# An adaLN transformer block on one Trainium2 core: its beginning laid out in another order

## The chip, the core and the metric

One core of one Trainium2 chip runs the whole block in one launch. TensorE (PE in the profile) multiplies, VectorE (DVE), ScalarE (ACT) and GpSimd (POOL) work on tiles in the on-chip memory, SyncE (SP) issues most of the transfers, and ACT and POOL issue some as well. The metric is the device time of one execution in microseconds.

## What is computed

`x` is 2 x 2048 x 256, `c` is 2 x 256, all in 32-bit floats. The block normalises and modulates `x`, runs causal attention with 16 heads of width 16, whose scores are scaled by a factor that depends on the distance between two positions, and then a mixture of eight experts in which each expert picks its own 512 tokens. The part below is the one that the change touches, up to the projections.

```
mod = (silu(c) @ wmod).reshape(2, 6, 1, 256)
sa, ca, ga, sb, cb, gb = mod[:, 0] ... mod[:, 5]
ga = (2 * (ga >= 0) - 1) * max(|ga|, 0.25)          # gb in the same way
h = layernorm(x) * (1 + ca) + sa
q, k, v = h @ Wq, h @ Wk, h @ Wv
R_hat = (1 + exp(v_h)) / (1 + exp(v_h - w_h * |i - j|))     # one factor for each head and distance
x = x + ga * (attention(q, k, v, R_hat) @ Wo + bo)
h = layernorm(x) * (1 + cb) + sb
x = x + gb * mixture(h)
```

## The kernel before

The kernel is written out by hand for each engine: every engine runs its own list of instructions from top to bottom, and the lists meet at semaphores (`wait_ge`). Nothing is scheduled by a tool, so an instruction that waits holds up all that stands behind it on its engine. A queue of transfers is worked off in the order in which its engine issued it.

The stage that the change touches is the beginning. The 4096 tokens are 32 tiles of 128. Eight groups `g` of four tiles (512 tokens) go through a pipeline:

- DVE takes mean and variance of each tile (`norm_group`, L425, eight tiles at a time, as `x` comes in four parts of 1 MB), ACT takes the root (`deviation`, L351), DVE divides and scales (`normed_tiles(g)`, L436).
- PE turns the group (`transpose_group(g)`, L554, eight transposes), ACT modulates one half out of PSUM into `ht` (L387) and DVE the other (`transposed(g)`, L448). The factors for it, `modt`, come from eight small products of `silu(c)` with the first 512 columns of `wmod` (L537).
- PE projects: four units `u` = 4g to 4g+3 for queries and keys (L579, three PSUM banks in turn) and then the values (L592). In what follows, proj(g) is the first product of group g at L579.
- Each unit is split into three bfloat16 parts: ACT casts (`split`, L366), DVE subtracts (`remainder(u)`, L456), ACT casts (`second`, L378), POOL subtracts (L319), SP stores to `q_split` or `k_split` (L279). Unit u may start on PE when `remainder(u-3)` has read its bank (L577).

Beside this stream run two other jobs. The gates and the shift and scale of the second norm are needed in every partition, so `silu(c)` is copied 128 times into `silu_bc` (L416), PE multiplies it with the last 1024 columns of `wmod` in four pieces (`mod_rows`, L542, two per batch, after the values of groups 1 to 4), and DVE makes the gates and the gated output weights of them (`gate_rows`, L474). The distance table `dist` is counted out by POOL (L299), clipped by DVE (`distances`, L418), put through an exponential by ACT (L363) and inverted by DVE (`factors`, L466, after group 1); SP stores it at unit 16 (L269).

Groups 6 and 7 are mixed with the first scores of the attention (`Opening`, L822). What follows, the attention over 16 heads and the mixture, is the same list in both kernels.

The first transfers stand on three queues. SP: part 0 of `x`, the three weights, parts 1 to 3 of `x`. ACT: `c`, the first 512 columns of `wmod`, the two distance vectors, the rest of `wmod`, `bo`. POOL: the identity, then the constants and five small loads.

Of the kernel before, what the change touches and what calls it, by code (L numbers as in the profile page):

```python
# [23 lines left out]
P = 128  # L24
B, N, D = 2, 2048, 256
H = 16
HD = D // H
# [25 lines left out]
def adaln_block(nc, x, c_t, wmod, wq, wk, wv, wo, bo, dist_w, dist_v, gate_t, ln_w, ln_b,  # L53
                fc1_t, b1, fc2_t, b2, consts, out):
    ctx = ExitStack()
    with ctx:
# [15 lines left out]
        inverse = dram("inverse", (H, TOK), F32)  # L72

# [119 lines left out]
        with ExitStack() as st, nc.Block() as block:  # L193
            sem = lambda name: st.enter_context(nc.semaphore(name))
            ld_x = [sem(f"ld_x{i}") for i in range(4)]
# [4 lines left out]
            bc_mm, gates_done = sem("bc_mm"), sem("gates_done")  # L200
# [10 lines left out]
            psum_rows = pbank[2][:, :].rearrange("p (i d) -> p i d", i=2)  # L211
# [14 lines left out]
            silu_bc = region_p[:, 0:KC * B * P].rearrange("p (k b m) -> p k b m", k=KC, b=B)  # L226
# [6 lines left out]
            gtmp = region_p[:, 1536:2048].rearrange("p (i d) -> p i d", i=2)  # L233
            XQ = NT // 4
# [18 lines left out]
            def _(sp):  # L253
                def load_x(i):
                    sp.dma_start(xs[:, i * XQ:(i + 1) * XQ, :],
                                 x[i * XQ * P:(i + 1) * XQ * P, :].rearrange("(t p) d -> p t d", p=P)).then_inc(ld_x[i], 16)

                load_x(0)
                for i, w in enumerate((wq, wk, wv)):
                    sp.dma_start(w_sb[:, i, :, :], w.rearrange("(k p) m -> p k m", p=P)).then_inc(ld_w, 16)  # L260
                for i in range(1, 4):
                    load_x(i)
# [3 lines left out]
                for u in range(4 * NG):  # L266
# [5 lines left out]
                    if u == 4 * (NG // B) + 1:  # L272

                        for i in range(SPLITS):
                            sp.wait_ge(st_split[i], 16 * 4 * (NG // B) // SPLITS)
                        sp.wait_ge(st_dist, 64)
                    sp.wait_ge(part3, u + 1)
# [16 lines left out]
            def _(pool):  # L294
                pool.dma_start(ident[:, :], consts[:, C_ID:C_ID + P]).then_inc(ld_ident, 16)
                for c in range(4):
                    if c:
                        pool.wait_ge(dist_iota, c)
                    nc.gpsimd.iota(dist[32 * c:32 * c + 32, :], [[-1, DQ]], base=N - 1 - c * DQ, channel_multiplier=0,  # L299
                                   allow_small_or_imprecise_dtypes=True).then_inc(dist_iota, 1)  # L300
                pool.dma_start(const_f, consts).then_inc(ld_rest, 16)
# [6 lines left out]
                pool.wait_ge(dist_iota, 4)  # L308
                nc.gpsimd.tensor_copy(bconst[:, :], const_f).then_inc(consts_done, 1)
                nc.gpsimd.memset(vblock[:, :, :, :], 0.0).then_inc(vblock_set, 1)  # L310
                pool.wait_ge(vblock_set, 1)
                nc.gpsimd.memset(vblock[:, :, :, HD:HD + 1], 1.0).then_inc(vblock_set, 1)
# [13 lines left out]
            def evacuate(act, split, second, opening, g):  # L326
                for i in range(4):
                    u = 4 * g + i
                    split(u)
                    if i >= 1:  # L330
                        second(u - 1)
                    if i < 3:
# [8 lines left out]
            def _(act):  # L341
# [5 lines left out]
                act.dma_start(wmod_sb[:, :, 2 * D:], wmod_v[:, :, 2 * D:]).then_inc(ld_rows, 16)  # L347
                act.dma_start(bo_sb[:, :], bass.AP(tensor=bo.tensor, offset=bo.offset, ap=[[0, P], [1, D]])).then_inc(ld_bo, 16)
                act.wait_ge(ld_c, 16)
                nc.scalar.activation(cs[:, 1, :, :], cs[:, 0, :, :], ACT.Exp, scale=-1.0).then_inc(silu_exp, 1)  # L350
                def deviation(i):  # L351
                    act.wait_ge(var_done, i + 1)
                    nc.scalar.activation(rstd[:, i * XQ:(i + 1) * XQ], rstd[:, i * XQ:(i + 1) * XQ],
                                         ACT.Sqrt).then_inc(sqrt_done, 1)

                deviation(0)

                def distance_exps():

                    act.wait_ge(ld_dist, 32)  # L360
                    nc.scalar.activation(dw_sb[:, 2:3], dw_sb[:, 1:2], ACT.Exp).then_inc(dist_exp, 1)
                    act.wait_ge(dist_iota, 5)
                    nc.scalar.activation(dist, dist, ACT.Exp, bias=dw_sb[:, 1:2], scale=dw_sb[:, 3:4]).then_inc(dist_exp, 1)  # L363

# [19 lines left out]
                for g in range(NG):  # L384
# [5 lines left out]
                    if g == 0:  # L390
                        deviation(1)
                        distance_exps()
                    if g >= 1:
                        evacuate(act, split, second, opening, g - 1)
                    if g in (1, 3):
                        deviation((g + 3) // 2)
# [1376 lines left out]
```

## Time and profile before

| | us |
|---|---|
| median of three runs (1529.26 to 1531.57) | 1530.48 |
| the profiled execution | 1522.02 |
| its span, first to last instruction | 1520.2 |
| first product on PE (L537) | 10.90 |
| proj(0) | 20.15 |
| proj(2) | 52.57 |
| proj(6), first scores right behind it | 102.66 |

PE is busy for 1420.9 us of the span, DVE 1201.0, ACT 1063.6, POOL 929.0. An instruction group's row in the timeline gives its start, its length and, in brackets, how long the engine had stood idle before it and who released it. A product that starts while the one before it is still draining overlaps it by 0.16 to 0.17 us in these rows, so the pace of PE is read from start to start.

### The profile page before, as it was taken

What the parts mean: (1) busy time and instruction counts of PE and PEld (TensorE: products, weight loads), DVE (VectorE), ACT (ScalarE), POOL (GpSimd) and SP (SyncE); (2) the same over time, 40 slices, a digit from 0 to 9 for tenths busy, and PEclk for the clock granted to TensorE, in tenths of its full rate; (3) what the DMA queues carried; (4) which work ended last, traced back from release to release, by engine and by line L of the source; (5) the groups of instructions that cost most, each with busy time, mean ns of one, the idle gap of its engine ahead of it and who ended that gap; (6) DMA issues with size and microseconds to landing.
All of it is one profiled execution on the core that took longest, in us unless ns stands there. A gap on an engine that the chain in (4) does not pass through costs nothing. (4 is left out here: it accounts for less than half of the span.)

```text
span 1520.2 us, 43944 instructions
## 1 busy us (share of the span) xinstructions
PE 1420.9 (93%) x16184; PEld 1133.2 (75%) x16342; DVE 1201.0 (79%) x3701; ACT 1063.6 (70%) x2294; POOL 929.0 (61%) x1542
## 2 busy tenths in 40 slices
PE   6999999999999999999999999999997658999997
PEld 4556888888888888888888888888875546676675
DVE  6659999999999999999999999999976696223221
ACT  3447888888888888888988889888874761212211
POOL 3338778877787777887787877878783002234222
PEclk9999999999999999999999999999998858999999
DMA  7364121222212222122221221212235334335431
GB/s 238 105 182 141 43 62 35 65 53 71 62 36 67 56 64 62 36 71 87 58 61 36 76 63 48 62 36 77 89 130 144 99 105 147 94 94 138 116 80 21
DMA packets 95416, 125.81 MB, mean 83 GB/s; under 512 B 25456, under 2 KB 77056, under 8 KB 93152
## 3 DMA queue, kind: packets, MB, share of 16 engines
q1 hardware_dynamic: 87434, 111.95, 24.5%
q0 software_dynamic: 6464, 9.29, 3.3%
q8 instruction: 129, 2.11, 0.6%
q10 hardware_dynamic: 1302, 1.74, 0.3%
q14 instruction: 87, 0.71, 0.1%
HBM read 92.78 MB, written 30.15 MB: 81 GB/s over the span
## 5 line engine op out<-in xcount | busy, mean ns | idle before, releaser
L897 PE MATMUL pbank<-region_s 128*128 128x384 bf16 (+3 forms) x1122 | 349.6, 344 | 8.6 <-issue 4.7
L911 PE MATMUL pbank<-ident,region_x 128*128 128x128 f32 x2048 | 329.4, 273 | 7.6 <-issue 4.9
L911 PE MATMUL pbank<-ident,region_a 128*128 128x128 f32 x2048 | 328.7, 274 | 4.5
L1020 POOL TENSOR_SCALAR region_x<-region_x,maxima 128x1664 f32<-128x1664 f32 (+3 forms) x128 | 202.3, 1581 | 175.1 <-ACT region_x L957 171.9
L911 PEld LDWEIGHTS pbank<-ident,region_a 128*128 128x128 f32 x2048 | 254.9, 141 | 41.8 <-ACT region_c L952 10.2
L988 DVE CUSTOM_DVE_ANT_0 region_x<-pbank,region_t,maxima 128x512 f32<-128x512 f32 (+1 forms) x416 | 269.2, 699 | 16.6 <-remote 16.6
L911 PEld LDWEIGHTS pbank<-ident,region_x 128*128 128x128 f32 x2048 | 252.1, 141 | 28.7 <-ACT region_o L952 6.5
L952 ACT ACTIVATE region_p<-pbank 128x512 f32<-128x512 f32 x384 | 224.1, 608 | 67.5 <-PE pbank L911 67.4
L952 ACT ACTIVATE region_o<-pbank 128x512 f32<-128x512 f32 x448 | 266.5, 618 | 0.2
L957 ACT ACTIVATE region_x<-region_x 128x384 f32<-128x384 f32 (+1 forms) x512 | 246.7, 508 | 0.0
L988 DVE CUSTOM_DVE_ANT_0 region_a<-pbank,region_t,maxima 128x512 f32<-128x512 f32 (+1 forms) x352 | 230.6, 694 | 18.2 <-remote 17.4
L1020 POOL TENSOR_SCALAR region_a<-region_a,maxima 128x1152 f32<-128x1152 f32 (+4 forms) x160 | 193.0, 1206 | 14.9 <-POOL maxima L1009 5.5
L952 ACT ACTIVATE region_c<-pbank 128x512 f32<-128x512 f32 x256 | 148.8, 596 | 48.3 <-PE pbank L911 44.8
L1460 ACT ACTIVATE region_a<-bank,b_sb 128x512 f32<-128x512 f32 x64 | 44.0, 687 | 192.5 <-PE bank L1374 192.5
L897 PEld LDWEIGHTS pbank<-region_s 128*128 128x128 bf16 x1280 | 117.4, 98 | 59.5 <-DVE maxima L988 42.4
L1727 POOL DMA_INDIRECT result<-region_a,idx_all x32 | 50.1, 1566 | 145.8 <-DVE region_a L1684 136.2
L988 DVE CUSTOM_DVE_ANT_0 region_a<-pbank,region_t 128x384 f32<-128x384 f32 (+2 forms) x256 | 137.2, 545 | 0.0
L926 PE MATMUL pbank<-region_o,vblock 128*32 128x128 f32 x3584 | 135.3, 275 | 0.8 <-ACT region_c L952 0.8
L957 ACT ACTIVATE region_a<-region_a 128x384 f32<-128x384 f32 (+1 forms) x256 | 132.5, 518 | 0.6 <-DVE maxima L988 0.6
L1001 DVE TENSOR_SCALAR region_a<-region_a,maxima 128x384 f32<-128x384 f32 (+2 forms) x160 | 119.2, 745 | 1.1
L1710 POOL DMA_INDIRECT region_c<-normed,idx_all x32 | 31.1, 970 | 134.1 <-DVE idx_all L1627 119.1
L1374 PE MATMUL bank<-region_a,region_x 128*128 128x512 f32 x256 | 111.2, 592 | 1.6 <-issue 1.6
(220 smaller groups left out, 2417.3 us busy)
## 6 DMA issues: line engine op xcount, KB each, us to landing
region_t<-factor_rows SPq DMA_DIRECT2D x16, 1024.0 KB, 6.0
region_s<-q_split SPq DMA_DIRECT2D x256, 64.0 KB, 2.3
region_s<-k_split SPq DMA_DIRECT2D x256, 64.0 KB, 2.3
region_x<-in_fc_t SPq DMA_DIRECT2D x16, 1024.0 KB, 8.9
q_split<-region_o SPq DMA_DIRECT2D x16, 384.0 KB, 2.6
k_split<-region_t SPq DMA_DIRECT2D x16, 384.0 KB, 2.6
heads_out<-region_o SPq DMA_DIRECT2D x254, 17.0 KB
region_x<-in_x SPq DMA_DIRECT2D x4, 1024.0 KB, 15.3
```

The lines of the kernel that those rows point to most:

```text
L897: nc.tensor.matmul(score_ps[bank_of(s)][:, 0:(hi - lo) * P], stacks[:, b, 0, t * P:(t + 1) * P], stacks[:, b, 1, lo * P:hi * P], start=Tru ...
L911: last = nc.tensor.transpose(turn_ps[(h * NR + j) % TB][:, q * P:(q + 1) * P], rows[t][:, k * P:(k + 1) * P], ident[:, :])
L926: last = nc.tensor.matmul(pv_ps[VW * q:VW * (q + 1), short, :], vblock[:, b, k, :], weight(r)[:, q * P:(q + 1) * P], start=(k == 0), stop= ...
L952: nc.scalar.activation(weight(j), turn_ps[(h * NR + j) % TB][:, :], ACT.Exp).then_inc(exp_done, 1)
L957: nc.scalar.activation(row, row, ACT.Relu).then_inc(relu_act, 1)
L988: nc.vector.tensor_tensor_reduce(out=rows[t][:, lo * P:hi * P], in0=score_ps[bank_of(h * NS + j)][:, 0:(hi - lo) * P], in1=factors[:, h % ...
L1001: nc.vector.tensor_scalar(row, by_blocks, 0.0, top(n), ALU.max, ALU.subtract).then_inc(shifted, 1)
L1020: nc.gpsimd.tensor_scalar(row, row, maxima[:, 4, n:n + 1], 1.0, ALU.add, ALU.mult).then_inc(shifted_pool, 1)
L1374: last = nc.tensor.matmul(fc1_ps[f % 2][:, :], w1_sb[i][:, k, f * P:(f + 1) * P], yt[:, i, k, :], start=(k == 0), stop=(k == KC - 1))
L1460: nc.scalar.activation(hidden[:, f, :], fc1_ps[f % 2][:, :], ACT.Gelu_apprx_tanh, bias=b1_sb[:, at(e), f].rearrange("p o -> p o")).then_in ...
L1710: nc.gpsimd.indirect_dma_start(y_sb[:, i, c, :], None, normed, bass.IndirectOffsetOnAxis(ap=idx_all[:, e, c:c + 1], axis=0)).then_inc(gath ...
L1727: nc.gpsimd.indirect_dma_start(out, bass.IndirectOffsetOnAxis(ap=idx_all[:, e, c:c + 1], axis=0), o_sb[:, e % 2, c, :], None, compute_op=A ...
```

## The change

- `x` comes in five parts of 4, 4, 8, 8 and 8 tiles (`X_PART`) on SP, the last two issued after the third has landed. The three weights move from SP's queue to ACT's, behind the two distance vectors. The rest of `wmod` is issued by ACT after the first root, `bo` after the second. POOL's constants and small loads wait for the third part of `x`.
- The distance table: POOL clips it and negates the weight, ACT's two exponentials stand ahead of the first root, and DVE inverts it in quarters between the four `remainder` of group 1.
- DVE: statistics and variances are two functions; `transposed(0)` stands ahead of `normed_tiles(1)`; the order for groups 0 and 1 is written out. PE: the transposes of group 1 come after the first unit of group 0.
- The modulation rows: PE multiplies `silu(c)` itself (two columns, one for each batch) in two pieces, DVE makes the gates on two partitions (`mod_gates`), SP stores them to `mod_out` and loads them back into all 128 partitions at units 12 and 14; DVE makes the gated weights at group 5.

```diff
-                load_x(0)
-                for i, w in enumerate((wq, wk, wv)):
-                    sp.dma_start(w_sb[:, i, :, :], ...).then_inc(ld_w, 16)
-                for i in range(1, 4):
+                for i in range(3):
+                    load_x(i)
+                sp.wait_ge(ld_x[2], 16)
+                for i in range(3, 5):
                     load_x(i)
...
+                    if u == 12:
+                        sp.wait_ge(rows_done, 2)
+                        for i in range(2):
+                            sp.dma_start(mod_out[:, 2 * i:2 * i + 2, :], mod_sb[i]).then_inc(st_rows, 16)
+                    if u == 14:
+                        sp.wait_ge(st_rows, 32)
+                        for b in range(B):
+                            spread_row = lambda lo, n: bass.AP(tensor=mod_out.tensor, ..., ap=[[0, P], [1, n * D]])
+                            sp.dma_start(attn_gate[:, b, :], spread_row(0, 1)).then_inc(ld_gates, 16)
+                            sp.dma_start(gates[:, b, :, :]..., spread_row(1, 3)).then_inc(ld_gates, 16)
...
+                pool.wait_ge(dist_iota, 4)
+                nc.gpsimd.tensor_scalar(dist, dist, 0.0, 1.0, ALU.max, ALU.mult).then_inc(dist_iota, 1)
+                pool.wait_ge(ld_dist, 32)
+                nc.gpsimd.tensor_scalar(dw_sb[:, 3:4], dw_sb[:, 0:1], -1.0, 0.0, ALU.mult, ALU.add).then_inc(dist_iota, 1)
...
+                pool.wait_ge(ld_x[2], 16)
                 pool.dma_start(const_f, consts).then_inc(ld_rest, 16)
...
-                act.dma_start(wmod_sb[:, :, 2 * D:], wmod_v[:, :, 2 * D:]).then_inc(ld_rows, 16)
-                act.dma_start(bo_sb[:, :], ...).then_inc(ld_bo, 16)
+                for i, w in enumerate((wq, wk, wv)):
+                    act.dma_start(w_sb[:, i, :, :], ...).then_inc(ld_w, 16)
...
+                act.wait_ge(ld_dist, 32)
+                nc.scalar.activation(dw_sb[:, 2:3], dw_sb[:, 1:2], ACT.Exp).then_inc(dist_exp, 1)
+                act.wait_ge(dist_iota, 6)
+                nc.scalar.activation(dist, dist, ACT.Exp, bias=..., scale=...).then_inc(dist_exp, 1)
                 deviation(0)
+                act.dma_start(wmod_sb[:, :, 2 * D:], wmod_v[:, :, 2 * D:]).then_inc(ld_rows, 16)
+                deviation(1)
+                act.dma_start(bo_sb[:, :], ...).then_inc(ld_bo, 16)
...
+                def factors(part):
+                    if part == 0:
+                        dve.wait_ge(dist_exp, 2)
...
+                    quarter = dist[:, part * DQ // 4:(part + 1) * DQ // 4]
+                    step(nc.vector.reciprocal(quarter, quarter))
...
-                    if 2 <= g < 2 + 2 * B:
-                        gate_rows(g - 2)
+                        if g == 2:
+                            factors(u - 4 * g + 4)
+                    if g == 3:
+                        statistics(4)
+                        variances(4)
+                    if g in (2, 3):
+                        mod_gates(g - 2)
+                    if g == 5:
+                        gated_weights()
...
-                def mod_rows(n):
+                def mod_rows(i):
...
-                        last = nc.tensor.matmul(pbank[2][:, :], silu_bc[:, k, b, :],
+                        last = nc.tensor.matmul(pbank[2][0:B, :], cs[:, 1, k, :],
...
-                    if g + 1 < NG:
+                    if 1 <= g < NG - 1:
                         transpose_group(g + 1)
...
+                        if (g, i) == (0, 0):
+                            transpose_group(1)
...
-                    if 1 <= g < 1 + 2 * B:
+                    if g in (1, 2):
                         mod_rows(g - 1)
```

ACT's list from the load of the first columns of `wmod` to the first root (`rstd`) reads before (`region_c` holds `wmod`, `c`, the distance vectors and the normed tiles, `region_a` the weights and `ht`, `region_o` the distance table):

```order
L344 DMA region_c<-in_wmod 128x2x512
L346 DMA region_c<-in_dist_w 128x1x1
L346 DMA region_c<-in_dist_v 128x1x1
L347 DMA region_c<-in_wmod 128x2x1024
L348 DMA region_c<-in_bo 128x256
L350 ACT_TABLE_LOAD
L350 ACTIVATE region_c<-region_c 128x4
L353 ACT_TABLE_LOAD
L353 ACTIVATE rstd<-rstd 128x8
```

and now:

```order
L366 DMA region_c<-in_wmod 128x2x512
L368 DMA region_c<-in_dist_w 128x1x1
L368 DMA region_c<-in_dist_v 128x1x1
L370 DMA region_a<-in_wq 128x2x256
L370 DMA region_a<-in_wk 128x2x256
L370 DMA region_a<-in_wv 128x2x256
L372 ACT_TABLE_LOAD
L372 ACTIVATE region_c<-region_c 128x4
L379 ACTIVATE region_c<-region_c 128x1
L381 ACTIVATE region_o<-region_o,region_c 128x544
L376 ACT_TABLE_LOAD
L376 ACTIVATE rstd<-rstd 128x4
```

Two exponentials, which wait for the distance vectors, now stand between the exponential of `silu` and the table load and root of the first part.

DVE's list from the copy of `modt` on, where PE waits for `region_a` (the half of `ht` that `transposed` writes), reads before:

```order
L503 COPY modt<-pbank 128x8
L504 TENSOR_SCALAR modt<-modt 128x4
L444 TENSOR_SCALAR region_c<-region_x,moments,rstd 128x256 x4
L452 TENSOR_SCALAR region_a<-pbank,modt 128x512
L428 BN_STATS region_c<-region_x 128x6 x8
L431 BN_AGGR moments<-region_c 128x2 x8
```

and now:

```order
L525 COPY modt<-pbank 128x8
L526 TENSOR_SCALAR modt<-modt 128x4
L467 TENSOR_SCALAR region_a<-pbank,modt 128x512
L455 RECIPROCAL rstd<-rstd 128x4
L459 TENSOR_SCALAR region_c<-region_x,moments,rstd 128x256 x4
L467 TENSOR_SCALAR region_a<-pbank,modt 128x512
L438 BN_STATS region_c<-region_x 128x6 x8
L479 TENSOR_TENSOR region_c<-pbank,region_o 128x512
L445 BN_AGGR moments<-region_c 128x2 x8
```

The write of `ht` (L452, now L467) has come ahead of the four normed tiles of group 1, and the first `remainder` (L479) stands inside the statistics of the third part of `x`.

Further down DVE's list, at the inversion of the table and the first `remainder` of group 1 (L464, now L479), it reads before:

```order
L469 TENSOR_SCALAR region_o<-region_o 128x544
L470 RECIPROCAL region_o<-region_o 128x544
L471 TENSOR_SCALAR region_o<-region_o,region_c 128x544
L472 MEMSET region_o 32x128
L452 TENSOR_SCALAR region_a<-pbank,modt 128x512
L440 RECIPROCAL rstd<-rstd 128x8
L444 TENSOR_SCALAR region_c<-region_x,moments,rstd 128x256 x4
L464 TENSOR_TENSOR region_c<-pbank,region_o 128x512 x2
```

and now:

```order
L467 TENSOR_SCALAR region_a<-pbank,modt 128x512
L455 RECIPROCAL rstd<-rstd 128x8
L459 TENSOR_SCALAR region_c<-region_x,moments,rstd 128x256 x4
L479 TENSOR_TENSOR region_c<-pbank,region_o 128x512
L485 TENSOR_SCALAR region_c<-region_c 128x1
L486 TENSOR_SCALAR region_o<-region_o 128x544
L488 RECIPROCAL region_o<-region_o 128x136
L479 TENSOR_TENSOR region_c<-pbank,region_o 128x512
L488 RECIPROCAL region_o<-region_o 128x136
```

The reciprocal of the table stood ahead of the first `remainder` of group 1 and now stands behind it, cut into four.

## Rows read from the trace of the kernel before

**Rows 1.** Windows: PE, PEld, DVE, ACT, POOL busy us (instructions); clock, DMA share, GB/s.

```profile
20.15:52.57 32.42, 27.83 (x85) 15.74 (x85) 23.59 (x67) 16.44 (x29) 9.09 (x8) 0.95 0.43 142
52.57:102.66 50.09, 50.09 (x175) 29.76 (x173) 30.37 (x75) 25.65 (x46) 18.28 (x16) 1.00 0.53 161
```

**Rows 2.** Timeline of PE: start us, length us, line, operation, count, [idle before, releaser].

```profile
10.90 3.54 PE L537 MATMUL pbank<-region_c 128*128 128x2 f32 x16 [10.90 <-DVEq L415]
14.30 1.95 PE L561 MATMUL pbank<-ident,region_c 128*128 128x128 f32 x8
18.42 1.94 PE L561 MATMUL pbank<-ident,region_c 128*128 128x128 f32 x8 [2.17 <-DVE region_a L452]
20.15 6.81 PE L579 MATMUL pbank<-region_a 128*128 128x512 f32 x12
28.25 1.98 PE L579 MATMUL pbank<-region_a 128*128 128x512 f32 x4 [1.29 <-DVE region_c L464]
...
43.02 3.21 PE L579 MATMUL pbank<-region_a 128*128 128x512 f32 x4 [3.30 <-DVE region_c L464]
...
52.57 7.11 PE L579 MATMUL pbank<-region_a 128*128 128x512 f32 x16
...
62.97 1.88 PE L550 MATMUL pbank<-region_c,region_p 128*128 128x512 f32 x4
64.69 1.04 PE L561 MATMUL pbank<-ident,region_c 128*128 128x128 f32 x8
...
102.66 1.88 PE L579 MATMUL pbank<-region_a 128*128 128x512 f32 x4
104.38 0.33 PE L897 MATMUL pbank<-region_s 128*128 128x384 bf16 x1
```

**Rows 3.** Window of PE, 44 to 45 us: busy us, granted clock, DMA share, GB/s.

```profile
44.00:45.00 1.00, 1.00 (x2) 0.50 0.00 0
```

**Rows 4.** Timeline of DVE.

```profile
6.62 2.71 DVE L428 BATCH_NORM_STATS2 region_c<-region_x 128x6 f32<-128x256 f32 x8 [6.62 <-DMA region_x<-in_x]
9.37 0.64 DVE L431 BATCH_NORM_AGGREGATE moments<-region_c 128x2 f32<-128x6 f32 x8
...
11.42 1.38 DVE L444 TENSOR_SCALAR region_c<-region_x,moments,rstd 128x256 f32<-128x256 f32 x4
...
14.76 2.79 DVE L444 TENSOR_SCALAR region_c<-region_x,moments,rstd 128x256 f32<-128x256 f32 x4
17.48 0.80 DVE L452 TENSOR_SCALAR region_a<-pbank,modt 128x512 f32<-128x512 f32 x1
...
27.52 1.28 DVE L464 TENSOR_TENSOR region_c<-pbank,region_o 128x512 f32<-128x512 f32 x2
...
35.65 3.55 DVE L470 RECIPROCAL region_o<-region_o 128x544 f32<-128x544 f32 x1
```

**Rows 5.** Timeline of ACT.

```profile
6.42 1.28 ACT L353 ACT_TABLE_LOAD   x1
10.25 0.21 ACT L353 ACTIVATE rstd<-rstd 128x8 f32<-128x8 f32 x1 [2.55 <-DVE rstd L433]
...
25.19 0.83 ACT L363 ACTIVATE region_o<-region_o,region_c 128x544 f32<-128x544 f32 x1
```

**Rows 6.** ACT's load of `wmod`, first columns: timeline; then count, KB, us to landing.

```profile
1.30 0.58 ACTq L344 DMA_DIRECT2D region_c<-in_wmod  x1
...
region_c<-in_wmod ACTq DMA_DIRECT2D x1, 512.0 KB, 7.9
```

**Rows 7.** Transfer queue of ACT (q10) from 3.0 to 5.0 us: packets, MB, share.

```profile
q10 hardware_dynamic: 272, 0.00, 7.6%
```

**Rows 8.** All transfer queues from 8.5 to 13 us: packets, MB, and packets by size.

```profile
DMA packets 903, 1.47 MB, mean 326 GB/s; under 512 B 325, under 2 KB 652, under 8 KB 903
```

**Rows 9.** Part 6 of the page: the loads of the table's spread rows, median us to landing.

```profile
region_t<-factor_rows SPq DMA_DIRECT2D x16, 1024.0 KB, 6.0
```

**Rows 10.** Timeline of SP: the first load of the table's spread rows, unit 17.

```profile
87.07 0.52 SPq L181 DMA_DIRECT2D region_t<-factor_rows  x1
```

More of the change, by code:

```diff
@@ L194, in adaln_block @@
             sem = lambda name: st.enter_context(nc.semaphore(name))
-            ld_x = [sem(f"ld_x{i}") for i in range(4)]
+            ld_x = [sem(f"ld_x{i}") for i in range(5)]
             vblock_set = sem("vblock_set")
@@ L324, in _, with evacuate @@
                     add_bias(nc, pool, g)
-            def evacuate(act, split, second, opening, g):
+            def evacuate(act, split, second, deviation, opening, g):
                 for i in range(4):
@@ L498, in _ @@
                 opening = Opening(emit)
-                norm_group(0)
+                statistics(0)
                 silu()
+                variances(0)
+                statistics(1)
+                variances(1)
                 normed_tiles(0)
@@ L504, in _ @@
                 nc.vector.tensor_scalar_add(modt[:, 2:4, :], modt[:, 2:4, :], 1.0).then_inc(modt_done, 1)
+                transposed(0)
                 normed_tiles(1)
-                for g in range(NG):
+                transposed(1)
+                statistics(2)
+                remainder(0)
+                variances(2)
+                remainder(1)
+                normed_tiles(2)
+                remainder(2)
+                remainder(3)
+                normed_tiles(3)
+                statistics(3)
+                variances(3)
+                for g in range(2, NG):
                     transposed(g)
-                    if g == 0:
-                        norm_group(1)
-                        distances()
                     if g + 2 < NG:
                         normed_tiles(g + 2)
-                    if g >= 1:
-                        for u in range(4 * g - 4, 4 * g):
-                            remainder(u)
-                            opening.until(beside(u))
-                    if g in (1, 3):
-                        norm_group((g + 3) // 2)
-                    if g == 1:
-                        factors()
-                    if 2 <= g < 2 + 2 * B:
-                        gate_rows(g - 2)
+                    for u in range(4 * g - 4, 4 * g):
+                        remainder(u)
+                        opening.until(beside(u))
+                        if g == 2:
[7 more added lines that the diff above has]
+                        gated_weights()
                 for u in range(4 * NG - 4, 4 * NG):
```

127 lines of the change are left out of this document (61 added, 66 removed).

## The prediction

> **What bounds the kernel now.** I read the windows first, to see in which stretch PE has room. From 52.57 to 102.66 us PE is busy without a break, 50.09 of 50.09 us, while DVE has 30.37 and ACT 25.65 [rows 1]. There only less work for PE helps. From 20.15 to 52.57 it is busy for 27.83 of 32.42 us at a mean clock of 0.95, and before 10.90 it does nothing [rows 1, 2]. So the beginning has three kinds of loss, and the timeline of PE shows each at its place [rows 2].
>
> First, proj(0) starts only at 20.15. Its last condition is DVE's half of `ht` (L452), which runs from 17.48 to 18.28 because the four normed tiles of group 1 stand ahead of it and took 2.79 us, twice the 1.38 of group 0 [rows 4]. PE waits 2.17 us for it, then turns group 1 [rows 2].
>
> Second, PE waits twice for a `remainder` (L464): 1.29 us ahead of 28.25 and 3.30 us ahead of 43.02 [rows 2]. Ahead of the second wait DVE was inverting the distance table, 3.55 us in one piece [rows 4]. Behind it the clock fell: at 44 to 45 us 0.50 was granted, the lower of the two levels, 1.2 GHz, after PE had stood still for 3.30 us [rows 2, 3]. Its price: from 43.02 to 52.57 are 9.55 us for a unit, the values, a modulation piece and eight transposes. At full clock a pass of four 512-column products takes 64.69 - 62.97 = 1.72, the values 62.97 - 52.57 - 4 x 1.72 = 3.52, and the transposes 1.04 - 0.16 = 0.88, together 7.84. So the fall cost 1.7 us [rows 2].
>
> Third, four modulation pieces of 1.72 us stand in PE's list, all between 43.02 and 102.66.
>
> **The start of proj(0).** The first two parts of `x` together are the old first part, in front of the same queue, so the second should land where DVE took up the old one, 6.62 [rows 4]; the first comes earlier. That is no longer what PE waits for. `wmod`'s first columns were issued at 1.30 and took 7.9 us, landing at 9.2 [rows 6]; POOL's constants now come later, which can only help, and I keep 9.2. The eight products for `modt` take 3.54 us [rows 2], so PE could turn group 0 from 12.75.
>
> The order of ACT's list puts something later. The first root now stands behind the exponential of the distance table, and this waits for the two distance vectors, which are queued on ACT's queue behind `wmod`. Before, nobody needed them until 25.19 [rows 5], so no row gives their landing; I bound it. It is not before 9.2, if they keep their place. The load of `c` just ahead, also in tiny pieces, was 272 packets for 256 pieces and went within two microseconds beside SP's stream [rows 7]; the vectors are 256 pieces as well. Of the 903 packets between 8.5 and 13 us 325 were still under 512 bytes [rows 8], but then three queues were full, and now POOL's is nearly empty. So the ends are 9.2 and 13.0, and I take 10.0, since most of the 16 engines will be through `wmod` before the last one is.
>
> The Trainium skill, page "DMA: Bandwidth & Descriptors", section "Queues, rings and completion order", says that an engine consumes a queue's descriptors in ring order and goes round the queues packet by packet. By that rule, which speaks against putting the exponential there, the vectors cannot pass `wmod`, and the sum is the one below; without it the time would be the first rival's 1518.2. The small packets after 8.5 agree with the rule, though no row says whose they are.
>
> From 10.0: the negation on POOL, a tiny operation taken at 0.2; the exponential 0.83; the table load 1.28; the root 0.21 [rows 5]; the reciprocal about 0.2 and four normed tiles 1.38 [rows 4]. Together 4.1, so the transposes of group 0 start at 14.1, against 14.30 before, and end 1.95 later [rows 2]. Now `transposed(0)` follows at once: 0.80 [rows 4], and 0.15 until PE starts, as from 18.28 to 18.42. proj(0) starts at **17.0**. The weights need 0.79 MB behind the vectors: at the 326 GB/s of [rows 8] 2.4 us, at half of it 4.8, so they land by 14.8 and are covered by 2.2 us. The part of POOL's work that was moved here (clipping) follows its counting and waits for no transfer; it is covered as long as it ends before the vectors land.
>
> **From proj(0) to proj(2).** The first unit comes at the slow pace that the first products had: 12 products took 6.65 start to start where three units need 5.16, so 1.5 us too many [rows 2]. I keep that, although PE stood still for less time ahead of it (the lower end is nothing). Unit 0 is through at 17.0 + 1.72 + 1.5 = 20.2. The transposes of group 1 follow: 21.1.
>
> From there two chains race; both counted from 21.1. PE: units 1 and 2 end at 3.4. DVE: `transposed(1)` 0.75 (0.80 less the overlap), statistics of part 2 2.7, `remainder(0)` 0.65, together 4.1 [rows 4]. Unit 3 waits for it: a stall of 0.7. Unit 3 and the values end at 9.4, the transposes of group 2 at 10.25, units 4 to 6 at 15.4. DVE goes on from 4.1: variances 0.8 (0.64 and a small add), `remainder` 0.65, reciprocal and four tiles 1.55, two `remainder` 1.3, four tiles 1.35, statistics of part 3 2.7, variances 0.8, `transposed(2)` 0.75, reciprocal and tiles 1.55, `remainder(4)` 0.65: 16.2 [rows 4]. Unit 7 needs that: a stall of 0.8. It ends at 17.9, values 21.4, modulation piece 23.1, transposes 24.0. So proj(2) stands at 21.1 + 24.0 = **45.1** instead of 52.57: **7.5 us** earlier. ACT's second and third roots stand in this chain too (its list waits for DVE's variances with `ht` of group 2 and the cast of unit 4 behind it), and they come back to DVE before it needs them.
>
> The quarters of the table cost DVE as much as before, but each stands behind a `remainder` that PE wants, in a group that has nothing else for DVE; the cover is PE's values and modulation piece, 5.2 us. If that cover fails, a stall of up to the quarter's 0.9 returns per unit.
>
> **From proj(2) on.** Two of the four modulation pieces go: 2 x 1.72 = **3.4 us** of PE, in a stretch without a pause [rows 1]. A piece with two columns of `silu(c)` streams the same 512 columns, so the two that stay keep their 1.72. DVE's gates are as long per piece, with two pieces fewer, and off the path. SP's new wait at unit 12 is for the second gates: piece two ends at 45.1 + 10.4 + 1.7 = 57.2, with five short operations for the gates behind it; unit 12 starts on PE at 58.1 and is stored only after its product and its chain of casts, so no store queues behind that wait. Were the gates late, the stores of units 12 and on would be, and ACT's cast of unit 16 waits for them. The spread loads at unit 14 are 1 MB of reading, like the spread table's 6.0 us [rows 9]. DVE needs them at group 5, more than ten microseconds later; the gated weights are only moved there, into a stretch in which DVE has 50.09 - 30.37 = 19.7 us of room [rows 1].
>
> **Sum.** 7.5 + 3.4 = 10.9. The lists that follow are unchanged and wait only for each other, and the first score follows proj(6) by 1.72 us in PE's order [rows 2], so I carry it to the end in full. The profiled execution takes 1522.0; it would be 1511.1. The three timed runs have a median of 1530.48, 8.5 above it, for which the profile shows no part in the beginning; the difference is carried over: **1519.6**.
>
> **The rivals.**
> - *The vectors do not hold the root up.* Then PE is bound by `wmod` at 9.2: 12.75 + 1.95 + 0.95 = 15.65, 1.35 earlier: 12.3 us, **1518.2**; without the slow first products 1516.7. For it speaks only that 1 KB is little.
> - *The vectors land as late as 13.0*, among 325 small packets [rows 8]. proj(0) at 20.0, gain 7.9: **1522.6**. Against it: fewer queues.
> - *DVE becomes the bound.* Unit 7 waits as long as before, 3.3 us (a late part 3 of `x` would do it, as it is issued only after part 2), and the clock falls again: 2.5 + 1.7 = 4.2 lost, gain 6.7: **1523.8**.
> - *Slower: the spread of the modulation rows.* 128 partitions read the same two rows out of DRAM, on SP's queue ahead of the stores of units 14 and 15, which unit 17's wait and the first load of spread table rows [rows 10] need. Between units 14 and 17 lie three units, values and transposes, 9.6 us. Beyond that each microsecond delays the attention. It decides against the change from 9.6 + 10.9 + 3.1 = 23.6 us on, four times the 6.0 of [rows 9]; at 30 us the time is **1540**.
> - *The change does not do what it says*: the attention takes the gain back at its first wait, **1530**. Against it: the first score starts with no wait [rows 2] and its table rows were asked for 17 us before [rows 2, 10].
>
> **How the numbers follow.** Forecast 0.58; vectors early 0.14; late 0.12; DVE bound 0.10; no effect 0.04; slower 0.02. What this kernel's runs can tell from no change is about 0.2%, 3.1 us. All of the first four are faster by more: 0.94, 0.04, 0.02. The range takes in 1516.7 and 1523.8 and a microsecond at either side for the spread of the runs: 1516 to 1525.
>
> **What would show it.** Right: ACT's first root at about 12.3 behind a table load that follows the distance exponential; proj(0) near 17.0; two stalls under a microsecond for `remainder`; full clock after proj(0)'s first unit; proj(2) near 45; modulation pieces only behind groups 1 and 2; proj(6) near 91.8. Wrong: a root long before or after 12.3, a stall of several microseconds at unit 3 or 7 with a clock of 0.50 behind it, or a first score that waits for a transfer.

## The result and the profile after

| | before | after | forecast |
|---|---|---|---|
| median of nine runs each, us | 1530.9 | 1524.9 | 1519.6 |
| ratio, 95% interval | | 0.9965 [0.9953, 0.9976] | 0.993 |
| gain (by the ratio, times the median before) | | 5.4 (3.7 to 7.2) | 10.9 |
| proj(0) | 20.15 | 19.62 | 17.0 |
| proj(2) | 52.57 | 52.20 | 45.1 |
| proj(6) | 102.66 | 98.94 | 91.8 |

By the timed runs the kernel became faster by half of what I had forecast; in the profile the first score came 3.72 us earlier, a third. The time lies at the upper end of the range (1516 to 1525). What is missing is the first term of the sum: proj(2) came 0.37 us earlier, not 7.5. The second term, two modulation pieces, is all there: proj(6) is 3.72 earlier, and 3.72 - 0.37 = 3.35 is what two pieces gave (forecast 3.4).

The timeline of PE after the change shows where the first term stayed; the rows answer to [rows 2].

```profile
8.13 3.57 PE L570 MATMUL pbank<-region_c 128*128 128x2 f32 x16 [8.13 <-DMA region_c<-in_wmod]
16.66 1.97 PE L592 MATMUL pbank<-ident,region_c 128*128 128x128 f32 x8 [4.96 <-DVE region_c L459]
19.62 3.42 PE L610 MATMUL pbank<-region_a 128*128 128x512 f32 x4 [0.99 <-DVE region_a L467]
22.87 1.04 PE L592 MATMUL pbank<-ident,region_c 128*128 128x128 f32 x8
23.75 3.60 PE L610 MATMUL pbank<-region_a 128*128 128x512 f32 x8
28.02 1.98 PE L610 MATMUL pbank<-region_a 128*128 128x512 f32 x4 [0.68 <-DVE region_c L479]
...
42.40 3.18 PE L610 MATMUL pbank<-region_a 128*128 128x512 f32 x4 [2.92 <-DVE region_c L479]
...
49.46 1.88 PE L581 MATMUL pbank<-region_c 128*2 128x512 f32 x4
51.27 1.09 PE L592 MATMUL pbank<-ident,region_c 128*128 128x128 f32 x8
```

PE is through with the small products for `modt` (L570) at 11.7 and then stands still for 4.96 us, because the normed tiles of group 0 (L459) are not there. Unit 3 waits 0.68 as forecast. Unit 7 waits 2.92 instead of 0.8, and behind it the clock was again at its lower level. In the window 44 to 45 of after the third number from the end is the granted clock, 0.50:

```profile
44.00:45.00 1.00, 1.00 (x2) 0.34 (x2) 1.00 (x2) 0.31 (x1) 0.23 (x1) 0.50 0.00 0
```

ACT's timeline says why the tiles of group 0 were late:

```profile
12.34 0.20 ACT L379 ACTIVATE region_c<-region_c 128x1 f32<-128x1 f32 x1 [5.39 <-DMA region_c<-in_dist_v]
12.62 0.84 ACT L381 ACTIVATE region_o<-region_o,region_c 128x544 f32<-128x544 f32 x1
...
13.47 1.28 ACT L376 ACT_TABLE_LOAD   x1
14.77 0.30 ACT L376 ACTIVATE rstd<-rstd 128x4 f32<-128x4 f32 x2
```

The distance vectors landed at 12.3, not at 10.0. That is 4.2 us behind `wmod`'s first columns, which released PE at 8.13; I had counted 0.8 behind a landing at 9.2. From there to the transposes it took 4.4 us, where I had counted 4.1. DVE's timeline, beside POOL's, says why unit 7 waited:

```profile
29.46 2.37 DVE L459 TENSOR_SCALAR region_c<-region_x,moments,rstd 128x256 f32<-128x256 f32 x4
31.75 1.28 DVE L479 TENSOR_TENSOR region_c<-pbank,region_t 128x512 f32<-128x512 f32 x2
32.95 3.06 DVE L459 TENSOR_SCALAR region_c<-region_x,moments,rstd 128x256 f32<-128x256 f32 x4
35.92 2.70 DVE L438 BATCH_NORM_STATS2 region_c<-region_x 128x6 f32<-128x256 f32 x8
...
41.66 0.68 DVE L479 TENSOR_TENSOR region_c<-pbank,region_o 128x512 f32<-128x512 f32 x1
```

```profile
28.71 1.16 POOL L339 TENSOR_TENSOR region_o<-region_c,region_o 128x512 bf16<-128x512 f32 x1 [2.36 <-ACT region_o L401]
30.05 1.30 POOL L339 TENSOR_TENSOR region_o<-region_c,region_o 128x512 bf16<-128x512 f32 x1 [0.18 <-ACT region_o L401]
33.16 2.37 POOL L339 TENSOR_TENSOR region_t<-region_c,region_t 128x512 bf16<-128x512 f32 x2 [1.81 <-ACT region_t L401]
```

The four normed tiles of groups 2 and 3 took 2.37 and 3.06 us instead of 1.38, both while POOL was subtracting. `remainder(4)`, which frees unit 7's bank, ended at 42.3. In the kernel before, the same tiles stood ahead of POOL's first subtraction, as DVE's and POOL's timelines of it show:

```profile
24.21 1.38 DVE L444 TENSOR_SCALAR region_c<-region_x,moments,rstd 128x256 f32<-128x256 f32 x4
...
26.23 1.38 DVE L444 TENSOR_SCALAR region_c<-region_x,moments,rstd 128x256 f32<-128x256 f32 x4
```

```profile
15.04 0.83 POOL L309 CAST bconst<-region_o 128x769 bf16<-128x769 f32 x1 [6.70 <-DMA b_sb<-in_b]
15.82 0.95 POOL L310 MEMSET vblock<- 128x1024 f32 x1
...
28.94 2.28 POOL L319 TENSOR_TENSOR region_o<-region_c,region_o 128x512 bf16<-128x512 f32 x2 [11.93 <-ACT region_o L380]
```

**The profile of before was a short execution.** 1522.0 against a median of 1530.9. A second profile of it took 1530.65 with the same beginning, so the table below counts from one place in all profiles: the last but one ACT row that fills `vblock` in the attention, at 1050.84 in before. From there to the end the lists of instructions are alike in all of them.

| kernel | proj(0) | wait at unit 7 | proj(2) | that row | earlier than in before by | from there to the end of the span | gain by timed runs |
|---|---|---|---|---|---|---|---|
| before | 20.15 | 3.30 | 52.57 | 1050.84 | | 469.4 | |
| before, second profile | 20.07 | 3.30 | 52.21 | 1050.64 | 0.20 | 478.1 | |
| after | 19.62 | 2.92 | 52.20 | 1046.89 | 3.95 | 475.3 | 3.7 to 7.2 |
| after_again | 19.88 | 2.90 | 52.44 | 1047.39 | 3.45 | 474.5 | |
| vectors_on_pool_queue | 17.76 | 2.90 | 49.70 | 1044.09 | 6.75 | 477.7 | 4.3 to 9.0 |
| pool_subtract_short | 19.74 | 0.24 | 48.56 | 1043.47 | 7.37 | 476.1 | 5.7 to 10.2 |
| pe_filled_wait | 19.71 | 0.33 | 51.76 | 1046.35 | 4.49 | 474.6 | 3.4 to 7.0 |
| rows_part_alone | 20.45 | 3.30 | 53.97 | 1048.88 | 1.96 | 474.2 | 2.9 to 5.8 |
| exponentials_late | 15.93 | 2.90 | 47.85 | 1043.32 | 7.52 | 475.9 | 4.6 to 8.9 |
| late_and_reordered | 15.96 | none | 44.87 | 1040.56 | 10.28 | 477.1 | 10.1 to 14.1 |

The gain column is the 95% interval of the ratio times the median of the kernel before on the same chip. Two things are to be read here. The attention keeps what the beginning won, to some tenths (in after the first score is 3.72 earlier and that row 3.95). What follows takes 474 to 478 us, whichever the kernel, and took 469.4 only in the one profile on which I worked. One place of that scatter is the first wait for rows of `inverse` behind the attention, here in the first and the second profile of before:

```profile
1166.44 1.23 DVE L157 TENSOR_TENSOR region_c<-region_c,region_a 128x1024 f32<-128x1024 f32 x1 [5.18 <-DMA region_a<-inverse]
```

```profile
1168.77 1.23 DVE L157 TENSOR_TENSOR region_c<-region_c,region_a 128x1024 f32<-128x1024 f32 x1 [8.04 <-DMA region_a<-inverse]
```

So single profiles, compared end to end, would have said that the change gives nothing (1522.0 and 1524.9). Compared at one row ahead of the scatter they say 3.5 to 4.0, and the timed runs 3.7 to 7.2.

### The profile page after: what moved, and what is told of

It is laid out like the page before. It is cut to its first block and busy times, and to the rows that moved or that the text cites. A ratio compares the mean times of both kernels' runs of the same rounds, so it can differ in the third digit from the quotient of the medians.

```text
span 1522.2 us, 44081 instructions
## 1 busy us (share of the span) xinstructions
PE 1434.8 (94%) x16334; PEld 1131.3 (74%) x16334; DVE 1200.0 (79%) x3693; ACT 1060.2 (70%) x2293; POOL 930.8 (61%) x1544
## 5 line engine op out<-in xcount | busy, mean ns | idle before, releaser
L930 PE MATMUL pbank<-region_s 128*128 128x512 bf16 (+3 forms) x1280 | 400.1, 349 | 4.2 <-DVE maxima L1021 3.5
L944 PEld LDWEIGHTS pbank<-ident,region_a 128*128 128x128 f32 x2048 | 255.0, 141 | 41.6 <-ACT region_c L985 10.1
L930 PEld LDWEIGHTS pbank<-region_s 128*128 128x128 bf16 x1280 | 117.4, 98 | 59.4 <-DVE maxima L1021 45.1
```

The source lines that it names most:

```text
L930: nc.tensor.matmul(score_ps[bank_of(s)][:, 0:(hi - lo) * P], stacks[:, b, 0, t * P:(t + 1) * P], stacks[:, b, 1, lo * P:hi * P], start=Tru ...
L944: last = nc.tensor.transpose(turn_ps[(h * NR + j) % TB][:, q * P:(q + 1) * P], rows[t][:, k * P:(k + 1) * P], ident[:, :])
```

## The experiments

**1. The profile of before once more** (`before_again`): no edit.

> The kernel before, unchanged, profiled once more. Its first profile took 1522.0 us, 8.9 below the median of its nine timed runs (1530.9), while the profile of the changed kernel, 1524.9, is its median. In that first profile the beginning agrees with the order of the list, and what comes before 1200 us is 4.0 us later than in the changed kernel. Theory 1: the stage between the last scores of the gate and the first expert (1240 to 1300 us) differs from run to run, by waits that no instruction of the kernel explains, and the first profile was a lucky one; then this profile has proj(0) at 20.1 and proj(6) at 102.7 within 0.5, but takes 1528 to 1533, and the added time lies in that stage. Theory 2: the runs differ in the beginning, by when the transfers land; then proj(6) comes at 105 or later. Theory 3: they differ by an even slowing; then each stage is longer by 0.5%.

1530.65, with proj(0) at 20.07, the wait of 3.30 at unit 7 and the first score at 104.02 (before: 104.38). The first expert's product came at 1292.14 instead of 1285.17. From the gate's last group of products (L1326) to it, it took 27.2 us instead of 21.8: 5.5 of the 8.5 us by which the two spans differ arose there, and 2.3 at the wait for `inverse` shown above. The beginning was the same and the late stage was not, as theory 1 has it.

**2. The vectors on POOL's queue.**

```diff
-                for i, v in enumerate((dist_w, dist_v)):
-                    act.dma_start(dw_sb[:, i:i + 1], ...)
                 pool.dma_start(ident[:, :], consts[:, C_ID:C_ID + P]).then_inc(ld_ident, 16)
+                for i, v in enumerate((dist_w, dist_v)):
+                    pool.dma_start(dw_sb[:, i:i + 1], ...)
```

> The changed kernel, with the two distance vectors loaded from POOL's queue, behind the identity, instead of from ACT's queue behind the first columns of wmod; ACT's list is otherwise the same. In the changed kernel the vectors landed at 12.3 us, the first root ran at 14.8 and proj(0) started at 19.6. Theory (the vectors' place in the queue sets the start): they land at 8 to 9.5, the root runs at 11 to 12, and proj(0) starts at 15.7 to 16.5, 3 to 4 us earlier; the rest shifts with it, so 1521 to 1522. Rival (the start is set by wmod or the weights, or each small piece is slow on every queue): proj(0) moves by less than 1 us and the time stays at 1524 to 1526.

1523.8, ratio 0.9956 [0.9941, 0.9972]. The vectors still needed 7.7 us, on a queue with only the identity ahead of them; POOL's timeline:

```profile
2.72 0.64 POOL L312 DMA_DIRECT2D region_c<-in_dist_v  x1
...
10.53 0.19 POOL L321 TENSOR_SCALAR region_c<-region_c 128x1 f32<-128x1 f32 x1 [2.36 <-DMA region_c<-in_dist_v]
```

They were 1.9 us earlier, and so was proj(0) (17.76), where I had expected 3 to 4. `wmod`'s first columns came later than in after (PE's first product for `modt` at 10.47, behind that load). The loads of this run, with KB and us from issue to landing:

```profile
ident<-in_consts POOLq DMA_DIRECT2D x1, 64.0 KB, 5.8
...
region_c<-in_c_t ACTq DMA_DIRECT2D x1, 2.0 KB, 3.7
region_c<-in_dist_w POOLq DMA_DIRECT2D x1, 0.5 KB, 7.3
region_c<-in_dist_v POOLq DMA_DIRECT2D x1, 0.5 KB, 7.7
```

So taking the vectors out from behind `wmod` was worth 1.9 us, between the theory and the rival. What makes up the 7.7 that stay is not separated. It is not the small pieces alone: the identity ahead of them on the same queue took 5.8, and `c`, also in tiny pieces, took 3.7 on ACT's queue. But they did hold the engines. Between 7 and 8 us POOL's queue took up 63.8% of the engines' time with 19 packets, and all queues together moved 36 GB/s, against 212 in the same microsecond of after; that `wmod` came later for this reason is likely and was not tested. In the time this kernel cannot be told from the change.

**3. POOL's subtraction short for units 0 to 3.** The third part of these units is left out but for eight columns, and zeros are set there at the start, so that POOL is nearly idle while DVE makes the normed tiles of groups 2 and 3.

```diff
-                    nc.gpsimd.tensor_tensor(parts[u % SPLITS][:, 2, :], rest[:, u % SPLITS, :], ...
+                    w = 8 if u < 4 else GW
+                    nc.gpsimd.tensor_tensor(parts[u % SPLITS][:, 2, 0:w], rest[:, u % SPLITS, 0:w], ...
```

> The changed kernel, with POOL's subtraction of units 0 to 3 done on 8 columns instead of 512 (the third part of these units is left out, so their queries and keys are a little less exact). In the changed kernel DVE's normed tiles of groups 2 and 3 took 2.37 and 3.06 us while POOL subtracted, against 1.38 otherwise, and unit 7 waited 2.92 us, with the clock at half behind it. Theory (POOL's work beside DVE doubles the normed tiles, and this makes the wait): both take 1.4, the wait of unit 7 falls to 0.3 or less, the clock stays full, and proj(2) comes 4 to 4.5 us earlier; 1520 to 1521. Rival (the wait comes from elsewhere in DVE's list, such as the third part of x landing late): the normed tiles get shorter but unit 7 waits for 2 us or more; 1523 to 1525.

1522.2, ratio 0.9948 [0.9933, 0.9963]. DVE's tiles of groups 2 and 3, and the unit behind them on PE:

```profile
30.19 1.38 DVE L463 TENSOR_SCALAR region_c<-region_x,moments,rstd 128x256 f32<-128x256 f32 x4
...
32.68 1.38 DVE L463 TENSOR_SCALAR region_c<-region_x,moments,rstd 128x256 f32<-128x256 f32 x4
```

```profile
40.45 1.99 PE L614 MATMUL pbank<-region_a 128*128 128x512 f32 x4 [0.24 <-DVE region_c L483]
```

Both are back at 1.38, the wait at unit 7 is 0.24, the clock does not fall, and proj(2) is 3.64 earlier with proj(0) where it was (of the 4 to 4.5 expected, 0.6 went to a longer slow pace behind proj(0)). POOL's work is the cause of the slow tiles, and these are the cause of the wait. By the timed runs alone this kernel cannot be told from the change.

**4. PE kept busy in the wait.** Three products whose result nobody reads stand ahead of unit 7.

```diff
+                        if u == 7:
+                            for k in range(3):
+                                nc.tensor.matmul(pbank[2][:, :], w_sb[:, 0, 0, 0:P], ht[:, 1, 0, :], start=True, stop=True)
                         if u >= PB:
                             pe.wait_ge(rest1, u - PB + 1)
```

> The changed kernel, with three more products of 512 columns ahead of unit 7 into a bank that nobody reads, some 2.6 us of work in a wait of 2.92 us, so that PE does not stand still there. Theory (the fall of the clock behind that wait costs 1.7 us by itself): the granted clock stays at 1.00 between 39 and 50 us, unit 7 still starts at 42.4, the stretch from unit 7 to proj(2) takes 7.9 us instead of 9.8, and the whole 1522.5 to 1523.5. Rival (the fall costs nothing that is not made up later, or comes from something else): 1524 to 1526.

1524.9, ratio 0.9966 [0.9954, 0.9978], not to be told from the change itself. PE's timeline:

```profile
40.58 2.74 PE L609 MATMUL pbank<-region_a 128*128 128x512 f32 x6
43.65 1.98 PE L613 MATMUL pbank<-region_a 128*128 128x512 f32 x4 [0.33 <-DVE region_c L479]
```

The clock stays full, and from unit 7 to proj(2) there are 8.11 us instead of 9.80, the 1.7 that the fall of the clock was priced at. The same 8.11 stand in runs 2, 3 and 6 and the same 9.80 in run 8, so the price does not hang on this run. But in this execution PE's slow pace behind proj(0) lasted longer (the transposes of group 1 took 1.91 instead of 1.04, units 1 and 2 3.82 instead of 3.60), which gave 1.2 of it back. The price of the fall is shown by the traces; a gain in the time is not. Nor is it shown that the products kept the clock up: in runs 2 and 6 PE stood still for 2.90 us at the same place, and there too no fall followed. In after and run 8 the transposes of group 1 took 1.04 and the clock fell; in runs 2, 4 and 6 they took 1.76 to 1.91 and it did not.

**5. The modulation rows alone**, on the kernel before: two pieces instead of four, `mod_gates`, the stores at unit 12 and the spread loads at unit 14 as in the change; all else as before.

> The kernel before with one part of the change alone: modulation rows for both batches at once (two pieces instead of four), written to memory and spread by loads; x, the loads and the distance table stay as before. Theory (this part was priced rightly, two pieces of 1.72 fewer, the spread hidden): proj(2) stays at about 52.5, first score matmul 3.4 earlier than in the kernel before on this chip (104.0 to 100.6), time 3.4 below the kernel before, a ratio of about 0.998. Rival (the stores and the spread loads cost on SP's queue what the pieces save): first score matmul earlier, but the time within 1 us of the kernel before.

1525.8, ratio 0.9972 [0.9962, 0.9981]: a gain of 2.9 to 5.8. In the profile the first score comes at 102.43, 1.95 earlier, not 3.4. Of the two pieces' 3.4 us 1.4 were lost ahead of proj(2), mostly because the lower clock lasted longer than in before (0.50 from 42 to 48 us, in before from 44 to 47; the values behind unit 7 took 4.65 instead of 4.13). From proj(2) to proj(6) PE took 46.7 instead of 50.1: the two pieces. The timed gain takes in the 3.4 of the theory and leaves out the rival's 1 us; the spread loads cost nothing that shows.

**6. The exponentials late.** In the changed kernel, the two exponentials go behind the last root, and the inversion of the table two groups later.

```diff
-                act.wait_ge(ld_dist, 32)
-                nc.scalar.activation(dw_sb[:, 2:3], dw_sb[:, 1:2], ACT.Exp).then_inc(dist_exp, 1)
-                act.wait_ge(dist_iota, 6)
-                nc.scalar.activation(dist, dist, ACT.Exp, ...).then_inc(dist_exp, 1)
                 deviation(0)
...
                     if g in (1, 3):
                         deviation((g + 5) // 2)
+                    if g == 3:
+                        act.wait_ge(ld_dist, 32)
+                        nc.scalar.activation(dw_sb[:, 2:3], dw_sb[:, 1:2], ACT.Exp).then_inc(dist_exp, 1)
+                        act.wait_ge(dist_iota, 6)
+                        nc.scalar.activation(dist, dist, ACT.Exp, ...).then_inc(dist_exp, 1)
...
-                        if g == 2:
+                        if g == 4:
                             factors(u - 4 * g + 4)
```

> The changed kernel, with the two distance exponentials taken from ahead of the first root and put behind the last one (and the table's inversion in quarters two groups later), so that nothing of the first norm waits for the distance vectors. Theory (the late vectors set proj(0) at 19.62): the first root then waits only for its own statistics, the transposes of group 0 start behind the modulation product at about 11.7, proj(0) at 14.7 to 15.7 (about 4 to 5 earlier); unit 7's wait of 2.9 beside POOL's subtractions stays, since nothing was done on it; time 3 to 5 below the changed kernel, about 1521. Rival (the weights or the third part of x, landing 11.5 to 15.7, bind right behind the vectors): proj(0) starts earlier but units 1 to 3 or group 2 wait for it longer, proj(2) less than 2 earlier, time within 1.5 us of the changed kernel.

1523.1, ratio 0.9956 [0.9942, 0.997]. PE's timeline:

```profile
11.83 1.97 PE L593 MATMUL pbank<-ident,region_c 128*128 128x128 f32 x8 [0.30 <-DVE region_c L460]
15.93 3.78 PE L611 MATMUL pbank<-region_a 128*128 128x512 f32 x4 [2.13 <-DMA region_a<-in_wv]
...
39.74 1.98 PE L611 MATMUL pbank<-region_a 128*128 128x512 f32 x4 [2.90 <-DVE region_c L480]
```

proj(0) is 3.7 earlier, and now waits for the last of the weights, as the rival had it; but proj(2) is 4.35 earlier, 1.7 of it because the clock did not fall. At the row of the table 3.57 are left. By the timed runs alone this kernel (4.6 to 8.9) and the change (3.7 to 7.2) cannot be told apart, so the 3 to 5 us expected of the time are not shown; the rows show 3.6.

**7. Late exponentials and another order on DVE.** As 6, and besides:

```diff
                 normed_tiles(3)
+                remainder(4)
+                remainder(5)
                 statistics(3)
                 variances(3)
-                for g in range(2, NG):
+                transposed(2)
+                remainder(6)
+                remainder(7)
+                normed_tiles(4)
+                mod_gates(0)
+                for g in range(3, NG):
                     transposed(g)
...
-                    if g in (1, 3):
-                        deviation((g + 5) // 2)
+                    if g in (2, 3):
+                        deviation(g + 1)
```

> The exponentials late as in the run beside it, and besides VectorE's order of the stretch of unit 7: the remainders of units 4 and 5 ahead of part 3's statistics, those of 6 and 7 ahead of group 4's normed tiles, the first modulation rows behind them, and the third root one group later on ScalarE. Nothing is left out. Theory (both causes of the lost gain are mended): proj(0) at about 15, unit 7 waits 0.3 or less, clock full, so proj(2) 29 behind proj(0), at 44 to 45, first score matmul near 93, time 9 to 12 below the kernel before, 1518 to 1521. Rival (VectorE as a whole is the bound of the beginning, not its order): the wait at unit 7 goes, but one of 2 or more comes at a later unit of groups 2 and 3, proj(2) at 47 or later, time no better than the run with the exponentials late alone.

**1518.5, ratio 0.9921 [0.9908, 0.9934]**: the version that beats both. PE's and DVE's timelines:

```profile
31.72 7.03 PE L618 MATMUL pbank<-region_a 128*128 128x512 f32 x16
38.59 3.62 PE L633 MATMUL pbank<-region_a 128*128 128x256 f32 x16
```

```profile
27.00 2.36 DVE L460 TENSOR_SCALAR region_c<-region_x,moments,rstd 128x256 f32<-128x256 f32 x4
...
30.49 3.06 DVE L460 TENSOR_SCALAR region_c<-region_x,moments,rstd 128x256 f32<-128x256 f32 x4
34.25 0.69 DVE L480 TENSOR_TENSOR region_c<-pbank,region_o 128x512 f32<-128x512 f32 x1 [0.71 <-ACT region_o L393]
```

The tiles beside POOL are as slow as before, but `remainder(4)` now stands ahead of part 3's statistics, and the units 4 to 7 run through in one piece, at the full clock. proj(2) stands 28.9 behind proj(0), as expected; the first score came at 94.22, 1.2 later than expected. DVE as a whole is not the bound of this stretch; its order was.

**8. The change once more** (`after_again`): no edit.

> The changed kernel itself once more, for a second profile of it. Theory (the beginning is the same in every run, the late stage between the gate at 1259 and the first expert at 1285 is not): proj(0) within 0.3 of 19.62, first score matmul within 1 of 100.66, while the distance from the gate to the first expert differs by some us from the 26.0 of the first profile. Rival (the late stage costs the changed kernel the same in each run): that distance again 25.5 to 26.5.

1523.7, the beginning as in the first profile (proj(0) 19.88, first score 100.89). From the gate (1259.25) to the first expert (1284.57) it took 25.3 against 26.0, not the difference of some us that the theory had. So the change has no short late stage such as the first profile of before had (21.8); two profiles don't say more than that.

## Why the prediction was half right

- **"So the ends are 9.2 and 13.0, and I take 10.0": the step that failed first.** They landed at 12.3. I had taken the lower part because most of the engines would be through `wmod` by then. That was the wrong thing to ask: `wmod` was through earlier than I had counted, at 8.13 instead of 9.2, and in run 2, with only the identity ahead of them on their queue, the vectors still needed 7.7 us. Cost: 2.6 us at proj(0) (19.62 for 17.0), 2.3 of them the landing and 0.3 the chain behind it. Run 6 shows what the wait as a whole was worth until the weights bind, 3.7. These landed at 15.7, not by 14.8; that cost nothing here, but the first rival, with proj(0) at 15.65, left it out.
- **"reciprocal and four tiles 1.55" and "four tiles 1.35", for groups 2 and 3: the step that failed second.** They took 2.37 and 3.06. A row of 2.79 for four tiles stood in [rows 4], and I used it to explain the old proj(0) without asking what made it slow. POOL was at work beside it then too, with the cast at 15.04 and the fill at 15.82 of the fence above. The change itself brought the tiles of groups 2 and 3 beside POOL's subtractions. Run 3 shows that it was POOL's work. Cost at unit 7: 2.92 for 0.8, so 2.1.
- **Full clock behind unit 7: wrong.** Behind the wait 0.50 was granted again; 1.7 (9.80 us to proj(2) for 8.11). The wait went ahead of it, but does not explain it by itself: in runs 2 and 6 a wait of 2.90 had no fall behind it. What decides stays open.
- These make 2.6 + 2.1 + 1.7 = 6.4 of the 7.1 us by which proj(2) missed 45.1. Of the remaining 0.7 about half lies ahead of unit 7, where a pass ahead of a wait takes 1.88 to its end and I had counted 1.72, and about half behind it (8.11 us at full clock where I had counted 7.8; the modulation piece took 1.81 start to start, not 1.72).
- **The rivals** "vectors as late as 13.0" (gain down by 3.0) and "DVE becomes the bound" (down by 4.2) both came true. I had treated them as alternatives; together they leave 10.9 - 7.2 = 3.7, and 3.72 is what the first score shows. That it meets to the tenth is luck: the measured parts are 6.4, and the 0.7 that neither rival had fills the rest. One part of the second was wrong: the late part 3 of `x`, which I gave as the likely way to it, played no part.
- **Right**: the order of ACT's list as what holds the first root; the wait of 0.7 at unit 3; two pieces fewer (3.35 for 3.4); the spread of the rows at no cost; quarters of the inversion without a stall; the gain of the beginning carried through the attention. The slow first unit, 3.25 us start to start for 3.22, was right by luck: run 4, whose list is the same up to unit 7, took 1.2 us longer from proj(0) to there than after did, at that pace.
- **The base.** The sum was made against a profile 8.5 us below the median and the difference, "for which the profile shows no part in the beginning", was carried over. That held: in the second profile it lay behind the attention (478.1 for 469.4).

The prediction leaned on the Trainium skill, page "DMA: Bandwidth & Descriptors", section "Queues, rings and completion order": on each engine a queue's descriptors are consumed in ring order. The trace agrees: PE was released by `wmod`'s first columns at 8.13, and the vectors behind them landed at 12.3. But taking the vectors out of that order was worth only the 1.9 us of run 2.

On the slow tiles, the Trainium skill, page "SBUF — State Buffer", section "Who interferes with whom", says that a VectorE scalar operation in a two-port mode and a GpSimd operation lock one pair of ports against each other, each for a whole instruction. The lock agrees with the trace: of the 24 tiles up to 55 us the median took 0.41 and the longest 1.25. In groups 2 and 3 three tiles took 1.24 to 1.25; each began while one of POOL's subtractions of 1.16 to 1.30 ran and ended 0.1 to 0.2 us after it.

```profile
L459 DVE TENSOR_SCALAR region_c<-region_x,moments,rstd x24: 401/410/1252, 15.2 to 55.2; 128x256 f32<-128x256 f32 x24
```

Whether these tiles ran in a two-port mode no row shows. Another scalar operation was held up in the same way: the last one on the table (L490, 128x544) took 1.24 at 48.86, beside POOL's 48.65 to 49.81, and 0.50 in before (L471, at 39.24) with POOL idle. The statistics (L428 in before, 2.70 at 31.50 beside POOL's 31.46 to 33.74) and the quarters of the reciprocal (L488, 0.99 at 46.20 and 47.84) were not slowed.

## What to carry to other kernels

A row that is twice as long as its like is a cost that waits for its cause: look at what the neighbouring engine did in those microseconds, and ask whether the change moves other instructions beside the same neighbour. The two loads of tiny pieces came late on both queues tried here; the cheapest cure was to move the work that needs them, not the loads. And where a stage late in the program scatters by several microseconds, compare kernels at a row ahead of it, and price two rivals that do not exclude each other together as well as apart.

## What was not expected of the hardware

- Two loads of 128 four-byte pieces, 1 KB in all, took 7.3 and 7.7 us on a queue with one 64 KB load ahead of them (itself 5.8), and landed at 12.3 us behind a 0.5 MB load. While POOL's queue worked on them, all queues together moved 36 GB/s (run 2, 7 to 8 us; 212 in after).
- Four normed tiles took 1.38 us alone and 2.37 to 3.06 beside POOL's subtractions; statistics of the same columns, 2.70 for eight, were not slowed.
- How long PE keeps the slow pace of proj(0)'s first unit varies between executions: the transposes of group 1, right behind proj(0)'s first unit, took 1.04 (after), 1.35 (run 3), 1.76 (run 6), 1.81 (run 2) and 1.91 us (run 4). The granted clock does not show that pace: in after it reads 1.00 from 20 to 22 us, where two products fall into each microsecond, as few as at 0.50 between 44 and 45. A wait of 2.9 at unit 7 was followed by a fall of the clock in after and run 8, and not in runs 2 and 6; the fall cost 1.7 us in after and, by the same stretch in run 5 (10.89 us for 8.11), 2.8 there.
